# Two-layer flamingo block: layer-two normalisation moved to ScalarE, wider value products, and rows scattered at six points

**Profiler page.** How to read it: one execution, slowest core, us unless ns; L and a number is a source line. 1 busy time by engine, 2 the same in 40 slices (tenths; PEclk the granted TensorE clock), 3 DMA queues, 4 the chain that set the end, 5 groups by cost and what they waited for, 6 DMA issues and landing times.

```text
span 1259.1 us, 40181 instructions
## 1 busy us (share of the span) xinstructions
PE 1088.9 (86%) x13845; PEld 901.0 (72%) x13845; DVE 920.2 (73%) x3061; ACT 754.5 (60%) x1629; POOL 543.4 (43%) x699
## 2 busy tenths in 40 slices
PE   6788888887776399999999688888888888999998
PEld 3566666665555199999999556666666667999997
DVE  4677867876677555554554279999999977988887
ACT  4787777776664055555554267777777774444443
POOL 2114455545444534444443656666666531212220
PEclk7999999998998699999999789999999999999999
DMA  6222211111110233333332311211121100000000
GB/s 188 86 78 70 81 48 52 47 45 48 52 36 22 71 94 96 93 98 93 96 92 64 82 43 48 49 44 47 47 49 44 40 7 1 27 25 17 25 17 26
DMA packets 116781, 71.89 MB, mean 57 GB/s; under 512 B 51736, under 2 KB 105240, under 8 KB 116632
## 3 DMA queue, kind: packets, MB, share of 16 engines
q1 hardware_dynamic: 108440, 53.13, 15.5%
q0 software_dynamic: 8192, 16.79, 4.5%
HBM read 45.88 MB, written 22.94 MB: 55 GB/s over the span
## 4 chain that ended last, share of the span: by engine, by line
PE 45%; DVE 27%; issue 19%; POOL 4%; SPq 3%; DMA 1%; ACT 1%; DVEq 0%; POOLq 0%; ACTq 0%
PE ps_m L1784 10%; DVE mx L1007 6%; DVE xn L955 5%; PE ps_p L1669 4%; PE ps_m L1669 4%; DVE Pr L1013 3%; POOL rs L587 3%; PE ps_s L1501 3%; PE ps_s L1770 3%; PE ps_s L1771 3%; PE ps_s L1772 3%; DVE st L942 2%; PE ps_s L1657 2%; PE ps_s L1659 2%; PE ps_s L1658 2%
## 5 line engine op out<-in xcount | busy, mean ns | idle before, releaser
L738 ACT ACTIVATE PT<-ps_p 128x512 f32<-128x512 f32 x320 | 187.6, 597 | 53.4 <-PE ps_p L1544 23.8
L1007 DVE TENSOR_REDUCE mx<-ps_s 128x8 f32<-128x512 f32 x256 | 169.0, 680 | 48.5 <-PE ps_s L1501 48.5
L822 ACT ACTIVATE Kbd<-ps_s,c 128x512 f32<-128x512 f32 x128 | 87.8, 688 | 113.4 <-PE ps_s L1659 113.1
L658 POOL DMA_INDIRECT w1a<-louts,gi x128 | 124.8, 975 | 64.5 <-DVE mx L1007 36.0
L1544 PE MATMUL ps_p<-cst,Pr 128*128 128x128 f32 x1024 | 148.1, 279 | 0.5 <-DVE orow L1279 0.4
L576 POOL TENSOR_TENSOR spare<-spare 1x1 f32<-1x1 f32 x99 | 21.3, 215 | 291.0 <-DVE b1s L1362 151.0
L1784 PE MATMUL ps_m<-xn3T 128*128 128x128 f32 x1136 | 138.0, 275 | 0.3 <-ACT xn3T L888 0.3
L1784 PEld LDWEIGHTS ps_m<-xn3T 128*128 128x128 f32 x1136 | 132.7, 192 | 0.5 <-issue 0.5
L888 ACT ACTIVATE xn3T<-ps_s,b1s 128x256 f32<-128x256 f32 x284 | 111.2, 475 | 26.1 <-PE ps_s L1772 26.1
L616 POOL DMA_INDIRECT lists<-xn3T,pos x80 | 78.8, 985 | 106.5 <-DVE mx L1007 80.6
L1544 PEld LDWEIGHTS ps_p<-cst,Pr 128*128 128x128 f32 x1024 | 122.0, 145 | 1.7 <-issue 0.9
(11 more groups left out here) (221 smaller groups left out, 2783.4 us busy)
## 6 DMA issues: line engine op xcount, KB each, us to landing
xn3T<-lists SPq DMA_DIRECT2D x71, 128.0 KB, 2.1
louts<-xn3T SPq DMA_DIRECT2D x71, 128.0 KB, 1.8
ctxg<-in_ctxT SPq DMA_DIRECT2D x32, 256.0 KB
Kbd<-in_ctxT SPq DMA_DIRECT2D x512, 8.0 KB
out<-x SPq DMA_DIRECT2D x16, 256.0 KB, 2.3
w1a<-in_L_ffn_W SPq DMA_DIRECT2D x8, 256.0 KB, 3.2
w2a<-in_L_ffn_W SPq DMA_DIRECT2D x8, 256.0 KB, 3.6
Pr<-in_ctxT SPq DMA_DIRECT2D x16, 128.0 KB, 2.4
```

The source lines that it names most:

```text
L658: nc.gpsimd.indirect_dma_start(ysb[g.par][:, s_, t, :], None, louts, bass.IndirectOffsetOnAxis(ap=gi[g.par][:, c:c + 1], axis=0)).then_inc ...
L738: return nc.scalar.activation(dst, src, ACT.Copy)
L1007: V.tensor_reduce(mx[g.par][:, q, :], per_key(ps_s[:, q, :]), AX, ALU.max).then_inc(max_done, 1)
```

**Timings so far.**

- median of three runs: 1257.97 us (1256.32 to 1258.82)
- the profiled execution: 1260.81 us, its span 1259.1 us
- TensorE matmuls: 1088.9 us busy, 86%
- TensorE weight loads: 901.0 us, 72%
- VectorE: 920.2 us, 73%
- ScalarE: 754.5 us, 60%
- GpSimd: 543.4 us, 43%
- granted clock of TensorE, mean: 0.958

**Reference program.**

```python
x = x + tanh(g_xattn[0]) * L0_xattn(layernorm(x), ctx, ctx)      # 16 heads of 8, Wq Wk Wv Wo with biases
x = x + tanh(g_ffn[0])   * L0_ffn(layernorm(x))                  # 8 experts, the best 2 of a token, gelu, F = 512
x = x + tanh(g_xattn[1]) * L1_xattn(ctx, ctx, layernorm(x), mask)  # per-head 8x8 Wq Wk Wv, mask, Wo
x = x + tanh(g_ffn[1])   * L1_ffn(layernorm(x))                  # 4 experts weighted per token, relu, F = 256
```

**Modification.** Six things change; the line numbers behind "after" are those of the changed kernel.

1. Layer two's normalised rows are made by ScalarE, as an activation with scale `rs` and bias `nb`, where `nb = -mean * rs` is a new instruction of VectorE on a 128x4 tile (`shifts`, after L1051). VectorE keeps statistics and layer one's normalisation. The orders of ScalarE and TensorE in layer two change with it.
2. Layer two's turned rows `xn2T` are copied once, to `xn3T` alone, and the gate's logits read them there.
3. The value products have their heads as columns and the tokens of two batches as rows: 4 matmuls of 128x128 for a group of layer one where 8 of half the size stood, 2 for each group in place of 8 in the late values. The halves of a batch and of a head pair are put apart by the copies, of which VectorE now takes half (`late_halves`) and ScalarE half.
4. Layer one's scatters have six points in a step, A to F, in place of four quarters of a list. C, D, E and F also wait for the values matmuls of the group before or lie behind them.
5. Layer one's low maxima (`mxl`) follow the high ones directly.
6. The start of layer two: keys and mask of its first two groups are loaded during the expert stage; the gathers of groups 1 to 3 are issued before the first step, and wait until all late values are done; VectorE's combinations and statistics of the first groups are written between the late halves.

```diff
+            def late_halves(some):          # VectorE
+                for i in some:
...
+                    dve.wait_ge(v1_done, i + 1)
+                    V.tensor_copy(late_to(n, 1, 0), late_from(i, 1, 0))
+                    V.tensor_copy(late_to(n, 1, 1), late_from(i, 1, 1)).then_inc(v1_odd, 1)
...
+            def shifts(step_):
+
+                dve.wait_ge(ln_rs, ln_step(step_))
+                V.scalar_tensor_tensor(nb[:, :], mv[:, :, 0], -1.0, rs[:, :], ALU.mult, ALU.mult).then_inc(nb_ready, 1)
...
                     now(high_maxima, 0)
+                    now(low_maxima, 0)
                     now(maximum, 0, 0)
-                    now(low_maxima, 0)
...
+            def normalise(g, slot, dst, step_, s_out):     # ScalarE
+                act.wait_ge(nb_ready, step_.k + 1)
+                for j in range(2):
+                    nc.scalar.activation(dst[:, j, :], x[:, 2 * g.k + j, :], ACT.Identity, bias=nb[:, slot + j:slot + j + 1],
+                                         scale=rs[:, slot + j:slot + j + 1]).then_inc(s_out, 1)
...
             def scatter_at(g, point):           # GpSimd
+                spots = {2: "AD", 4: "ABCD", 6: "ABCDEF"}.get(len(rows), "")
+                if point in spots:
+                    scatter(*rows[spots.index(point)])
...
                 if have(0):
                     pool.wait_ge(max_done, g.count(4, 3))
-                rows_moved(1)
                 if g.layer == 0:
-                    if have(0):
-                        pool.wait_ge(sub_done, g.count(2, 2))
-                    rows_moved(2)
+                    scatter_at(g, "B")
+                    if have(-1) and rows_due(g.k):
+                        pool.wait_ge(pv_done, g.plus(-1).count(4, 4))
+                    scatter_at(g, "C")
...
+                if g.layer == 0:
+                    scatter_at(g, "D")
+                    if len(rows_due(g.k)) == 6:
+                        pool.wait_ge(on_ready, g.plus(-1).count(1, 1))
+                    scatter_at(g, "E")
+                    scatter_at(g, "F")
...
+            gather_all(Group(0, 0, 1))
+            inverse_deviations(Group(0, -2, 1))
+            pool.wait_ge(v1_done, GROUPS // 2)
+            gather_all(Group(0, 1, 1))
...
-                w = wv[0][:, :].rearrange("p (j i d) -> p j i d", j=8, i=2)      # values, TensorE
                 for b in range(4):
-                    for i in range(2):
-                        ins = mm(v_bank[S * i:S * i + S, S * b:S * b + S].rearrange("p (j d) -> p j d", j=8),
-                                 ctxg[g.par][:, b, 0, :], w[:, :, i, :], start=True, stop=True)
+                    ins = mm(v_bank[:, P * b:P * b + P], ctxg[g.par][:, b, :, :].rearrange("p i k -> p (i k)"), wv[0][:, :],
+                             start=True, stop=True)
```

More of the change, by code:

```diff
@@ L426, in scores_read, with steps @@
                 pe.wait_ge(exp_done, last.count(4, q - 1))
-        def steps(eng, layer, step):
-            for s in range(-4, GROUPS + 4):
+        def steps(eng, layer, step, first=-4):
+            for s in range(first, GROUPS + 4):
                 step(Group(0, s, layer))
@@ L453, in _, with load_ctx @@
         def _(sp):
-            def load_ctx(g):
+            def load_ctx(g, heads_=range(H)):
                 tokens = sl(g.at(2 * GT), 2 * GT)
@@ L495, in step @@
             def step(g):
-                if g.plus(2).real() and (g.layer or g.k >= 0):
+                if g.plus(2).real() and g.k >= 0:
                     load_ctx(g.plus(2))
@@ L546, in _ @@
                     store_rows(0, k - 6)
+                if 8 <= k < 24:
+                    load_ctx(Group(0, k // 16, 1), range(2 * (k % 8), 2 * (k % 8) + 2))
                 if k == 6:
@@ L676, in step @@
                         pool.wait_ge(pv_done, g.plus(-1).count(4, 4))
-                    for n in range(4):
-                        rows_moved(n)
+                    for row in rows_due(g.k):
+                        scatter(*row)
                     return
@@ L725, in _, with gather_all @@
             pool.wait_ge(orow_done, 2)
-            steps(pool, 1, step)
+            def gather_all(g, slots=range(2)):
+                if 0 in slots:
+                    places(g)
+                for s_ in slots:
+                    for t in range(2):
+                        gather(g, s_, t)
+            gather_all(Group(0, 0, 1))
+            inverse_deviations(Group(0, -2, 1))
+            pool.wait_ge(v1_done, GROUPS // 2)
+            gather_all(Group(0, 1, 1))
+            gather_all(Group(0, 2, 1), (0,))
+            inverse_deviations(Group(0, -1, 1))
+            gather_all(Group(0, 2, 1), (1,))
+            gather_all(Group(0, 3, 1))
+            steps(pool, 1, step, 0)
             pool.wait_ge(xn2T_ready, 2 * GROUPS)
@@ L1414, in _ @@
             V.tensor_tensor(v1l, v1, v1h.bitcast(F32), ALU.subtract).then_inc(v1_split, 1)
-            steps(dve, 1, step)
+            steps(dve, 1, step, 0)
             link = chain(ent_step, 0)
@@ L1615, in logits @@
                 w = (wr0, wr1)[g.layer]
+                rows = xn3T[:, GT * g.k:GT * g.k + GT] if g.layer else xn2T[g.par][:, :]
                 n = w.shape[1]
```

170 lines of the change are left out of this document (105 added, 65 removed).

**After the run.** New time over old: 0.9817, so faster.

The changed kernel takes 1235.8 us (median of 8 runs, 1233.87 to 1239.76) against 1259.14 us before: 0.9817 of the time, 95% interval 0.9802 to 0.9833. 23 us were won where 40 were forecast. The time lies inside the stated range, 18 us above the forecast and 4 above the likeliest case's own range of 1204 to 1232; the range reaches that far for two rivals priced at 1233 and 1236, and neither of them came, so that 1235.8 falls inside it is luck. The profiled execution took 1234.31 us, its span 1232.6.

The account below looks back on a forecast made before the run. It took layer two as bound by VectorE, TensorE 1.1 us behind, and layer one's late steps as losing 2.84 us to pauses. 23 + 4 + 15 - 2 = 40 us off 1260.8 gave 1220.8, 1218 against the median; range 1198 to 1240.

Parts of the forecast that it names:

- likeliest case: Whole kernel: all terms come as summed, 1218 us, own range 1204 to 1232; chance 0.58.
- two rivals priced at 1233 and 1236: Layer one's late-step pauses stay (1233, chance 0.14); ScalarE becomes layer two's bound (1236, chance 0.10).
- layer-two steps: Layer two: normalisation on ScalarE shortens a step from 9.70 to 8.9 us (8.6 to 9.3); 23 us won.
- start of layer two: Between last expert matmul and layer two's first maximum: fewer late-value records, first maximum at 725; 4 us won, bounds 0 and 9.
- late steps of layer one: Layer one's seven late steps: moved scatters end the values-matmul pauses, 13.75 to 11.6 us each; 15 us won, bounds 0 and 17.
- steps with four scatters and with none: Layer one: early low maxima cost 0.08 us in sixteen steps, 0.12 in eight; 2 us lost, bounds 6 won, 5 lost.
- plan and experts: Expert stage: keys and masks of layer two's first two groups, loaded there, change nothing; 0 us.
- the rival in which ScalarE becomes the bound: Layer two: a ScalarE normalisation takes 0.57 us without overlap, step 9.5, gain 5 instead of 23; 1236 us, chance 0.10.
- slower: Layer two: second gather falls on the values matmuls, each step 2.84 us more, 11.7; 1289 us, chance 0.05.
- 0.2 for the two more scatters: Layer one's late steps: forecast 11.6 us is a four-scatter step's 11.36 plus 0.2 for two more scatters.
- the pauses stay: Layer one's late steps: values matmuls still pause after the scatters move, so the 15 us go; 1233 us, chance 0.14.
- The charge of 0.12: Layer one: early low maxima wait in full for the rounding directly ahead, 0.12 us a step; charged in the first eight steps.

**Why the prediction came out as it did.**

The profiles differ by 26.5 us, forecast 40:

| term | forecast | measured |
|---|---|---|
| layer-two steps | 23 | 12.8 |
| start of layer two | 4 | 3.7 |
| late steps of layer one | 15 | 11.1 |
| steps with four scatters and with none | -2 | -0.1 |
| first two steps (a context load) | 0 | -2.7 |
| plan and experts | 0 | -1.1 |
| last stage | 0 | 2.9 |

*Layer two.* The chain was right: with plain copies the step is close to the forecast one, with TensorE waiting for ScalarE's middle rows between two quarters. A normalisation takes 490 ns on ScalarE against 462 forecast, and a pair 0.88 against 0.83, so the rival in which ScalarE becomes the bound, with 569 and no overlap, did not come:

```profile
L855 ACT ACTIVATE xn<-x,nb,rs 128x128 f32<-128x128 f32 x100 | 43.9, 490 | 1.6 <-DVE nb L1051 1.4
```

VectorE is 8.30 busy against 8.0. That sum started from the step, 9.70; from the busy 9.52 it gives 7.8. The new instruction `nb` took 0.38 against 0.15, and 0.15 with plain copies.

The step that failed is that of the gathers. The rival "slower" priced a gather on the values matmuls, found 1.9 us of distance in the new layout, and called it the only mechanism on that side. The distance was 0.8 us in nearly every long step and 1.1 to 1.5 in the short ones; at 0.8 the matmuls took 1.4 us instead of 1.09, far from the 2.84 lost that it was priced at. What it did not see is that the last gather falls on the scores in every second step (1.5 us each), and wherever the four gathers were put, the step stayed between 9.24 and 9.5. Before the change TensorE's 1.12 us of waiting for On the earlier trace rows covered most of that, as the old kernel with plain copies shows; the forecast removed the wait and took its cover as gain. The 9.24 lies inside the forecast 8.6 to 9.3 only as the mean of 8.5 and 10.0, and the fullest engine is ScalarE (8.48), not TensorE (8.39). With 0.45 us a step put in, for 25 to 31 steps, the 23 become 9 to 12; 12.8 were measured.

*Late steps.* The 2.84 us of the earlier trace rows went, and so did the low clock. What was mis-sized is "0.2 for the two more scatters": they cost such a step 1.15 (12.6 against 11.43). The rival "the pauses stay" fell. The rule named with it, from the Trainium skill, Runtime: NRT & Kernel Launch, section Instruction fetch mechanics, that fetching is mostly hidden, is not refuted by that: from 332.8 to 345.4 us, around the pauses of the earlier trace rows, the profile lists 192 packets of indirect DMAs, 143 of plain ones and none of instructions. So these pauses are no load of instructions; they went when the scatters moved, and what they are stays open.

*Start.* The late values ran from 683.91 to 700.50, 16.6 us against 15.8; the chain behind them is the forecast one:

```profile
700.58 0.18 POOL L665 COPY gi<-place 128x4 int32<-128x4 int32 x1 [2.44 <-PE ps_s L1687]
...
707.47 1.26 DVE L1233 SCALAR_TENSOR_TENSOR x<-w1a,w_all,x 128x128 f32<-128x128 f32 x4 [4.08 <-DMA w1a<-louts,gi]
...
715.13 1.26 DVE L1233 SCALAR_TENSOR_TENSOR x<-w1a,w_all,x 128x128 f32<-128x128 f32 x4 [3.48 <-DMA w1a<-louts,gi]
...
717.03 1.23 DVE L1501 TENSOR_TENSOR rounded<-w1a,rounded 128x1024 fp32r<-128x1024 f32 x1
```

Index copy 700.58, first combination 707.47, second 715.13, low half of the expert weights 717.03, first maximum 718.68: 18.1 us against 18.0.

*Four scatters and none.* The charge of 0.12 and the broken values matmuls came as forecast; the total shows none of it, since four of the old steps, at a granted clock of 0.86 to 0.89, took 0.5 to 1.4 us more than the rest. Not seen was that the third scatter, now waiting for the values matmuls, stood in the chain to the inverse deviations: 0.5 us in each of twelve steps.

The first two steps and the last stage were no part of the forecast; the last stage took 229.0 to 233.0 us over the runs with its code unchanged, so its 2.9 is no finding.

**What to carry to other kernels.**

Before a wait is booked as gain, ask what it covers: here a stall of 1.1 us a step on TensorE had hidden most of what GpSimd's indirect DMAs cost it. When four such DMAs share a step of 9 us with long rows of small matmuls, moving them shifted the loss and did not remove it (9.24 to 9.5); plain copies of as many rows did remove it (8.80), but leave out the choice of rows, and fewer indirect DMAs were not tried. A DMA that waits for matmuls should not stand ahead of a short chain (here the inverse deviations) on its queue.

**What the hardware showed.**

An indirect DMA issued by GpSimd delays what small matmuls on TensorE hand on, until 1.4 to 1.7 us after its issue (scores at 845.71 after 844.25, turned probabilities at 847.07 after 845.34, scores at 341.90 after 340.19). Some gathers delay nothing, as that at 854.33, and why stays open; with plain copies from SyncE neither VectorE nor ScalarE waits more than 0.25 us for a result of TensorE in 25 steps (0.81 with the gathers).

VectorE's normalisation of 128x128 from SBUF takes 551 ns beside GpSimd's gathers and 421 without, ScalarE's 490 and 486. The Trainium skill, Trainium Architecture — The Big Picture, section What this means for kernel authors, says that on the engines' side of SBUF only VectorE and GpSimd share a port pair; the two numbers agree with that.
